# Softplus in two ScalarE operations, and a new table of places, in a fused Mamba and mixture-of-experts block

**Profiler page.** How to read it: one execution, slowest core, us unless ns; L and a number is a source line. 1 busy time by engine, 2 the same in 40 slices (tenths; PEclk the granted TensorE clock), 3 DMA queues, 4 the chain that set the end, 5 groups by cost and what they waited for, 6 DMA issues and landing times.

```text
span 4276.1 us, 58098 instructions
## 1 busy us (share of the span) xinstructions
PE 3526.6 (82%) x18160; PEld 2545.2 (60%) x18160; DVE 3719.1 (87%) x4584; ACT 3137.2 (73%) x5280; POOL 3641.0 (85%) x2205
## 2 busy tenths in 40 slices
PE   6677687989779898798978988898987889878986
PEld 2444465666556655467555774656755576557866
DVE  5999998998998989989899898979989898898931
ACT  6667576887758877689776887668876787768843
POOL 5999988999878989789988899889988889889831
PEclk8888797999979998899988999899998999989998
DMA  4433332656335654257543674436753466426656
GB/s 136 126 110 103 119 123 97 201 192 220 123 101 176 220 179 151 99 184 230 182 146 111 195 253 147 146 119 220 230 168 110 142 212 213 156 102 196 199 205 213
DMA packets 374654, 700.87 MB, mean 164 GB/s; under 512 B 31809, under 2 KB 205386, under 8 KB 370378
## 3 DMA queue, kind: packets, MB, share of 16 engines
q1 hardware_dynamic: 362058, 663.59, 46.9%
q0 software_dynamic: 12288, 33.57, 2.4%
HBM read 527.72 MB, written 169.35 MB: 163 GB/s over the span
## 4 chain that ended last, share of the span: by engine, by line
DVE 28%; PE 27%; issue 15%; POOL 14%; ACT 12%; DMA 4%; DVEq 0%; SPq 0%; another core or an unknown queue 0%; POOLq 0%; ACTq 0%
DVE h L1489 10%; DVE h L1486 7%; POOL drive L2016 7%; PE h_t L1259 5%; PE side L1293 5%; DVE y L1498 5%; ACT decay L1731 3%; POOL y L2034 3%; PE side L1434 2%; PE side L1426 2%; POOL drive L2022 1%; PE side L1277 1%; DVE stats L1553 1%; PE side L1300 1%; PE side L1397 1%
## 5 line engine op out<-in xcount | busy, mean ns | idle before, releaser
L2016 POOL TENSOR_TENSOR drive<-xu,b_row 128x1024 f32<-128x1024 f32 x960 | 2260.0, 2363 | 181.8 <-DVE h L1489 87.2
L1731 ACT ACTIVATE decay<-delta,neg_a 128x512 f32<-128x512 f32 x2048 | 1383.1, 691 | 468.9 <-DVE h L1489 286.1
L1259 PE MATMUL h_t<-ident,h 128*128 128x128 f32 x8192 | 1243.4, 298 | 455.3 <-DVE h L1489 178.4
L1259 PEld LDWEIGHTS h_t<-ident,h 128*128 128x128 f32 x8192 | 1039.3, 153 | 803.0 <-DVE y L1498 223.7
L1498 DVE SCALAR_TENSOR_TENSOR y<-h_t,c_col,y 128x512 f32<-128x512 f32 x1368 | 996.9, 729 | 119.1 <-PE h_t L1259 107.5
L2034 POOL TENSOR_TENSOR y<-y,scaled 128x512 f32<-128x512 f32 x616 | 785.3, 1275 | 80.8 <-ACT scaled L1752 80.3
L1489 DVE TENSOR_TENSOR_SCAN h<-decay,h,drive 128x512 f32<-128x512 f32 x512 | 652.8, 1275 | 15.7 <-ACT decay L1731 3.7
L1489 DVE TENSOR_TENSOR_SCAN h<-decay,drive 128x512 f32<-128x512 f32 x512 | 618.5, 1208 | 39.2 <-ACT decay L1731 24.2
L1486 DVE TENSOR_TENSOR_SCAN h<-decay,h,drive 128x512 f32<-128x512 f32 x448 | 571.8, 1276 | 39.6 <-ACT decay L1731 29.2
L1486 DVE TENSOR_TENSOR_SCAN h<-decay,drive 128x512 f32<-128x512 f32 x448 | 541.7, 1209 | 52.6 <-ACT decay L1731 32.5
L1752 ACT ACTIVATE scaled<-h_t,c_col 128x512 f32<-128x512 f32 x616 | 415.7, 675 | 65.5 <-PE h_t L1259 64.9
(11 more groups left out here) (304 smaller groups left out, 4337.7 us busy)
## 6 DMA issues: line engine op xcount, KB each, us to landing
expert_w<-in_w SPq DMA_DIRECT2D x344, 512.0 KB, 4.6
b_row<-b_dram SPq DMA_DIRECT2D x240, 512.0 KB
x_dram<-xu SPq DMA_DIRECT2D x16, 2048.0 KB, 10.1
delta_dram<-prep_work SPq DMA_DIRECT2D x60, 512.0 KB, 3.1
delta<-delta_dram SPq DMA_DIRECT2D x60, 512.0 KB, 5.3
ys_dram<-work SPq DMA_DIRECT2D x40, 512.0 KB, 6.6
work<-xs_dram SPq DMA_DIRECT2D x38, 512.0 KB, 5.2
prep_work<-xz_dram SPq DMA_DIRECT2D x32, 512.0 KB
```

The lines of the kernel that those rows point to most:

```text
L1259: t = pe.e.transpose(h_t[i % N_H_T][:, c * P:(c + 1) * P], its_h[:, c, :], ident[:, :])
L1731: act.e.activation(decay[:, i % N_DECAY, :], delta[:, c, its], ACT.Exp, scale=neg_a[:, c, w % 2, n:n + 1]).then_inc(decay_made, 1)
L2016: op = pool.e.tensor_tensor(drive[:, k % N_DRIVE, :], xu[:, w % 2, c, :], b_row[:, row % N_B_ROW, :], ALU.mult)
```

**Starting point.**

| what | value |
|---|---|
| median time | 4276.8 us |
| profiled execution: time, span | 4277.29 us, 4276.1 us |
| TensorE matmul busy | 3526.6 us (82%) |
| VectorE busy | 3719.1 us (87%) |
| ScalarE busy | 3137.2 us (73%) |
| GpSimd busy | 3641.0 us (85%) |
| chain that ended last, by engine | VectorE 28%, TensorE 27%, issue 15%, GpSimd 14%, ScalarE 12%, DMA 4% |

**Task.**

```python
def _ssm_branch(xz_half, z, conv_w, conv_b, Wx, Wdt, b_dt, A_log, Dp):
    x = jax.nn.silu(_causal_depthwise_conv(xz_half, conv_w, conv_b))
    dbc = x @ Wx.T
    delta = dbc[..., :DT_RANK]
    ...
    delta = jax.nn.softplus(delta @ Wdt.T + b_dt)
    A = -jnp.exp(A_log)
    dA = jnp.exp(delta[..., None] * A)
    bx = delta[..., None] * Bm[:, :, None, :] * x[..., None]
    ...
    def step(h, inp):
        dAi, bxi, ci = inp
        h = dAi * h + bxi
        return (h, jnp.einsum('ben,bn->be', h, ci))
    _, ys = jax.lax.scan(step, h0, (dA_t, bx_t, c_t))
    y = jnp.transpose(ys, (1, 0, 2)) + Dp * x
    return y * jax.nn.silu(z)
```

**Patch.** Before, softplus was `max(v, 0) + ln(1 + exp(-|v|))`: three ScalarE operations (`Abs`, `Exp`, `Ln`), then max and add on VectorE. Now it is `max(min(ln(1 + exp(v)), 17), v)`: two ScalarE operations (`Exp`, `Ln`), then min and max on VectorE. The tables `AT` and `BANK_USE` and the places of the first loads are new: most entries move by a few 256ths to a few steps. Two waits are new: `xn_copy` on the store of `xn` of the sequence before, and `x1_load` on the load before it.

```diff
-FIRST_EW = (-35810, -35806)
-B1_AT = -35788
-ZERO_AT = -35797
+FIRST_EW = (-35802, -35790)
+B1_AT = -35795
+ZERO_AT = -35775
...
-    "cw_store": [-35825, -35820, -35817, -35813, -35809, -35805, -35801, -35798],
...
+    "cw_store": [-35824, -35820, -35818, -35813, -35810, -35807, -35801, -35785],
...
-    "router_mm": [137, 295, 452, 611, 767, 923, 1072, 1175],
...
+    "router_mm": [136, 295, 452, 610, 767, 923, 1072, 1175],
...
+SOFT_MAX = 17.0
...
                     into = prep_half if w else delta[:, c, :]
-                    op = dve.e.scalar_tensor_tensor(out=into[:, half_of], in0=side[bank_of["dt_mm", index]][:, :],
-                                                    scalar=0.0, in1=log_parts[:, half_of], op0=ALU.max, op1=ALU.add)
+                    op = dve.e.scalar_tensor_tensor(out=into[:, half_of], in0=log_parts[:, half_of], scalar=SOFT_MAX,
+                                                    in1=side[bank_of["dt_mm", index]][:, :], op0=ALU.min, op1=ALU.max)
...
                     act.wait_ge(done["xn_turn"], nth("xn_turn", b, s, c))
+                    if b:
+                        act.wait_ge(done["xn_store"], 16 * nth("xn_store", b - 1))
...
-                    done_before = 2 * (nth("softplus", w, c, s) - 1)
-                    act.e.activation(log_part, side[bank_of["dt_mm", index]][:, :], ACT.Abs).then_inc(soft_step, 1)
-                    act.wait_ge(soft_step, done_before + 1)
-                    act.e.activation(log_part, log_part, ACT.Exp, scale=-1.0).then_inc(soft_step, 1)
-                    act.wait_ge(soft_step, done_before + 2)
+                    act.e.activation(log_part, side[bank_of["dt_mm", index]][:, :], ACT.Exp).then_inc(soft_step, 1)
+                    act.wait_ge(soft_step, nth("softplus", w, c, s))
                     op = act.e.activation(log_part, log_part, ACT.Ln, bias=1.0)
...
                     sp.wait_ge(x1_out[0], 16 * (b + 1))
+                    if b:
+                        sp.wait_ge(done["x1_load"], 16 * nth("x1_load", b - 1))
```

More of the change, by code:

```diff
@@ L34 @@
 PARTS = 256
-FIRST_EW = (-35810, -35806)
-B1_AT = -35788
-ZERO_AT = -35797
+FIRST_EW = (-35802, -35790)
+B1_AT = -35795
+ZERO_AT = -35775
 AT = {
-    "tok_load": [-35840, -35839, -35780, -35777, -35691, -35685, -35539, -35531, -35388, -35375, -35233, -35223,
-        -35078, -35069, -34919, -34913],
+    "tok_load": [-35840, -35839, -35780, -35778, -35689, -35683, -35544, -35531, -35388, -35377, -35231, -35225,
+        -35074, -35069, -34922, -34914],
     "const_load": [-35838, -35837, -35836, -35835, -35834, -35833, -35832, -35829, -35828, -35827, -35826],
@@ L49 @@
     "dt_bias_load": [-35831, -35830],
-    "tok_stats": [-256, -255, -253, -252, 25088, 25089, 27648, 27649, 87296, 87297, 93696, 93697, 151040,
-        151296, 159488, 159489, 216576, 216577, 224768, 225024, 283136, 283137, 288256, 288257, 349184, 349185,
-        352512, 352513, 414208, 414976, 418560, 418561, 526080, 526081, 526090, 526091, 526093, 526094, 526098,
+    "tok_stats": [-256, -255, -253, -252, 25088, 25089, 27648, 27649, 87040, 88064, 93952, 93953, 151296,
+        151297, 158464, 158720, 216832, 216833, 224260, 224768, 283904, 284160, 287490, 287491, 349696, 349697,
+        352257, 352258, 415744, 415745, 418560, 419328, 526081, 526082, 526089, 526090, 526093, 526094, 526098,
@@ L63 @@
[L63 to L69, removed]
@@ L97 @@
[L97 to L102, removed]
@@ L103 @@
[L103 to L106, removed]
[9 rows of a table removed]
-    "softplus": [-35810, -35809, -35808, -35807, -35806, -512, -511, -510, 16896, 19200, 19968, 19969, 21248,
[9 rows of a table removed]
@@ L126 @@
-    "delta": [-242, -241, -240, -239, -238, 0, 1, 2, 19456, 19457, 20480, 20481, 21760, 21761, 23296, 23552,
[9 rows of a table removed]
-    "x_store": [-35819, -35792, -35755, -35703, -35639, -35563, -35494, -35410, -35347, -35252, -35194, -35095,
-        -35037, -34940, -34886, -34786],
-    "b_store": [-35818, -35778, -35751, -35687, -35635, -35553, -35475, -35390, -35299, -35242, -35139, -35083,
-        -34991, -34939, -34843, -34768],
-    "b_row_load": [-35816, -35815, -35811, -35807, -35802, -35799, -35796, -35795, -35793, -35790, -35789,
[21 rows of a table removed]
@@ L478 @@
-    "out_store": [-35552, -35395, -35234, -35081, -34925, -34773, -34586, -34585, -34584],
-    "owners": [91136, 162560, 231680, 295424, 362752, 427264, 492800, 526106],
-    "take": [526122, 526123, 526124, 526125, 526126, 526127, 526128, 526132],
+    "tok_var": [-254, -251, 25344, 28160, 89088, 96256, 152064, 160257, 216834, 226816, 284416, 288000, 349952,
+        352768, 416000, 420864, 526083, 526092, 526095, 526100],
+    "neg_a": [-35819],
+    "tok_rstd": [-35840, -35839, 25344, 28160, 88576, 95744, 152064, 160512, 216576, 226304, 284672, 287745,
+        349696, 352768, 415744, 420352, 525825, 525829, 525832, 525833],
@@ new lines @@
+    "tok_apply": [-35840, -35839, -35838, -35837, 26112, 26113, 28672, 28673, 89857, 91904, 98305, 98560,
+        153344, 153600, 160258, 160259, 217088, 219648, 227584, 227585, 284928, 284929, 288512, 289024, 350976,
+        351232, 353280, 353281, 416256, 416257, 421632, 421633, 525568, 525569, 525572, 525573, 525580, 525581,
+        525587, 525588],
+    "xn_turn": [1536, 1537, 1538, 1539, 26368, 26369, 29440, 29441, 92672, 93696, 99840, 100096, 154114, 154115,
+        160769, 160770, 219906, 220928, 228098, 228099, 285184, 286208, 289536, 289537, 351744, 351745, 353792,
+        353793, 416768, 417792, 422144, 422145],
@@ new lines @@
+    "cw_make": [-35838, -35836, -35835, -35834, 2048, 4608, 6144, 7680],
+    "xn_copy": [-35836, -35835, -35834, -35832, 26880, 28928, 28929, 29440, 92930, 93952, 100096, 100097,
+        154880, 155136, 160768, 161024, 220416, 221186, 228098, 228609, 285440, 286976, 289280, 289281, 351233,
+        352512, 354048, 354049, 417536, 418048, 422144, 422145],
+    "d_make": [-35837],
+    "cw_store": [-35824, -35820, -35818, -35813, -35810, -35807, -35801, -35785],
+    "proj": [1540, 1541, 1542, 1543, 1544, 1545, 1546, 1547, 29952, 29953, 32001, 32256, 34304, 35072, 36864,
[4 rows of a table added]
@@ new lines @@
+    "d_store": [-35808],
+    "xz_copy": [-35833, -35830, -35828, -35826, -35824, -35823, -35822, -35820, 30208, 30209, 32768, 32769,
[5 rows of a table added]
+    "tap": [-250, -249, -248, -247, -246, -245, -244, -243],
+    "d_load": [-35806, -35557, -35404, -35253, -35095, -34934, -34780, -34718],
+    "xn_store": [-35784, -35762, -35662, -35527, -35355, -35189, -35044, -34907],
+    "xz_store": [-35825, -35823, -35822, -35821, -35774, -35764, -35763, -35759, -35661, -35653, -35649, -35645,
+        -35526, -35519, -35515, -35507, -35369, -35364, -35360, -35353, -35215, -35209, -35207, -35199, -35057,
+        -35053, -35049, -35040, -34902, -34897, -34894, -34885],
@@ new lines @@
+    "silu_x": [-35816, -35814, 11008, 38913, 73216, 110080, 138753, 170752, 204800, 238592, 271616, 304128,
+        337152, 369408, 403460, 435456, 468993],
+    "dbc_mm": [1548, 1549, 1550, 1551, 11520, 13056, 15104, 15105, 39424, 39425, 40960, 40961, 76800, 76801,
[4 rows of a table added]
+    "dbc_copy": [-35813, -35812, 15104, 15105, 39680, 41728, 77824, 78080, 111616, 113152, 139520, 142336,
+        174848, 179968, 205058, 206848, 242688, 248320, 272640, 274176, 307456, 313600, 337922, 340481, 371712,
+        378112, 404480, 405248, 437760, 444416, 469248, 470273],
@@ new lines @@
+    "c_turn": [1552, 1561, 15106, 17152, 41728, 41729, 79872, 80128, 117760, 117761, 143360, 148992, 176642,
+        186624, 207104, 208384, 244995, 249856, 274433, 275456, 309760, 315136, 338432, 341760, 375296, 379904,
+        406017, 406018, 441600, 448512, 472576, 472577],
+    "c_copy": [-35811, 512, 16896, 16897, 41984, 41985, 79872, 79873, 117760, 117761, 143360, 148992, 177408,
+        186624, 207104, 207872, 246272, 250369, 274944, 275456, 310016, 315648, 338176, 341760, 375040, 380416,
+        405760, 405761, 441345, 448512, 472832, 472833],
@@ new lines @@
+    "dt_mm": [1553, 1554, 1555, 1556, 1557, 1558, 1559, 1560, 15360, 17153, 19456, 19968, 20480, 20481, 22272,
[9 rows of a table added]
+    "softplus": [-35810, -35809, -35808, -35807, -512, -511, 0, 1, 15616, 19200, 19968, 19969, 21504, 21505,
[9 rows of a table added]
+    "delta": [-242, -241, -240, -239, -238, -237, -236, -235, 16896, 19456, 20224, 20225, 22272, 22273, 23552,
[9 rows of a table added]
+    "x_store": [-35819, -35793, -35754, -35709, -35640, -35560, -35492, -35408, -35350, -35251, -35179, -35094,
+        -35039, -34940, -34865, -34782],
+    "b_store": [-35817, -35792, -35753, -35691, -35629, -35539, -35483, -35383, -35310, -35233, -35151, -35072,
+        -35016, -34925, -34855, -34783],
@@ new lines @@
+    "b_row_load": [-35816, -35814, -35812, -35811, -35805, -35803, -35799, -35798, -35797, -35796, -35794,
[21 rows of a table added]
```

(98 more changed lines are left out.)

106 lines of the change are left out of this document (9 added, 97 removed), and 682 rows, old and new, of tables (AT, BANK_USE).

**Estimate beforehand.** VectorE was taken to set the pace where the change acts. From 4276.8 us, 14 us for the softplus led to about 4263 us and about 8 us for better order to 4255 us; range 4222 to 4284 us, 8 times in 10.

**Effect.** Run time went down by 1.4%.

The changed kernel takes 4216.87 us (median of 4 runs, 4210.12 to 4219.96) against 4277.65 us for the kernel before: ratio 0.9859, 95% interval 0.9837 to 0.988. It is faster by 1.4%, some 60 us, where 22 us were predicted, and outside the predicted range. The ratios and their intervals are taken over all runs of a comparison, so that they can differ a little from the ratio of the medians beside them.

A forecast was written before the change was run, and what follows sets the result against it.

The forecast's parts named there:

- VectorE sets the pace and ScalarE is mostly ahead: Middle stretch of 500 us: VectorE busy 447.51 us, ScalarE 373.94 us, so work taken off ScalarE mostly becomes idle time.
- the softplus is worth little, wherever it stands: VectorE's waits for ScalarE: 25 us at most from the shorter softplus, 14 us counted after part is given back.
- the prediction's own rule: VectorE's delta operation: each of 19 waits behind softplus shrinks by about 0.6 us, 11 us.
- a third of VectorE's waits for decays stands behind a softplus, 14 us: Before scans: of 68 decay waits, 23 taken to stand behind a softplus, each 0.6 us shorter, 14 us.
- the new places win 2% of VectorE's idle time, 8 us: Middle: 2% of VectorE's 52.49 us idle per stretch, over eight stretches, won by better order, about 8 us.
- pieces move by little and so the effect is little: Side work throughout: the new places move nearly every piece by little; about 8 us was counted for better order.
- the two new waits were met long before: The two new waits are for transfers of a sequence earlier and should have been met long before; no cost counted.
- VectorE's operation keeps its cost, and that 75.6 us leave ScalarE: Softplus: VectorE's operation keeps shape and cost; 128 Abs operations at 591 ns, 75.6 us, leave ScalarE.
- The way to the other side: Before scans: side work bursts on ScalarE lengthen decay waits by a third, 30 us, about 4293 us; slower given 0.12.

**Why the prediction was wrong.**

**Main cause.** The kernel is 60 us faster (4277.65 to 4216.87 us), and this is mostly the new places of the side work, alone and together with the shorter softplus. With the new places alone the kernel took 4246.32 us against 4273.14 us (0.9937), with the new softplus alone 4268.33 us (0.9983), with both 0.9859. That makes some 27 us for the places, some 7 us for the softplus and some 26 us that appear only with both, the last good to some 13 us either way. All of it is idle time of VectorE: its busy time stayed (3719.1 and 3720.5 us), its waits fell from 516.7 to 456.5 us. The waits for ScalarE's decays and softplus fell by 50.0 us, those for TensorE's turned tiles by 28.1 us, and those for GpSimd's drive grew by 16.6 us. The granted clock of the span was 0.911 before and 0.914 after, and TensorE was busy 17.1 us less; no run parts this from the new order, so a part of the fall at the turned tiles may be the clock's. The prediction had 14 us for the softplus and 8 us for the places.

**That VectorE sets the pace and ScalarE is mostly ahead: right for the old places.** There the operation taken off ScalarE made it 75.5 us less busy, and the kernel became some 7 us faster; ScalarE's idle time before decays rose from 468.9 to 500.2 us.

**That the softplus is worth little, wherever it stands: wrong, the first step that failed.** The prediction priced it by the waits of the trace before, 11 us behind softplus and 14 us behind decays, less some given back. In the old places its 14 us were at the far edge of what was measured there (7 us, 1 to 14 us). In the new places the same edit is worth some 33 us: with the three old operations put back there, the kernel took 4246.32 us (0.9937). A price read from the waits before the change holds for the order before it. With the old softplus in the new order VectorE waited for it 42 times, before 19 times. By the prediction's own rule 42 waits at 0.6 us would be 25 us, and the waits for softplus fell by 24.3 us there (48.7 to 24.4 us).

**That a third of VectorE's waits for decays stands behind a softplus, 14 us: wrong.** It was taken, not read. Of the 100.1 us (the prediction counted 89.7 of them and left out the scans' third form), 2.5 us have a softplus as the last other work of ScalarE ahead of the late decay. 27.9 us stand behind the experts' Gelu and 23.4 us behind the Silu of `x`. Stretches of ScalarE, and of VectorE, in the kernel before show one:

```profile
1532.47 0.71 ACT L1752 ACTIVATE y<-h_t,c_col 128x512 f32<-128x512 f32 x1
1533.20 1.28 ACT L1975 ACT_TABLE_LOAD   x1
1534.49 1.48 ACT L1975 ACTIVATE work<-work 128x1536 f32<-128x1536 f32 x1
1536.00 1.28 ACT L1977 ACT_TABLE_LOAD   x1
1537.29 0.69 ACT L1776 ACTIVATE xu<-side,chan_sb 128x512 f32<-128x512 f32 x1
1537.88 1.90 ACT L1731 ACTIVATE decay<-delta,neg_a 128x512 f32<-128x512 f32 x3
```

```profile
1535.05 0.73 DVE L1498 SCALAR_TENSOR_TENSOR y<-h_t,c_col,y 128x512 f32<-128x512 f32 x1
1538.59 1.22 DVE L1489 TENSOR_TENSOR_SCAN h<-decay,drive 128x512 f32<-128x512 f32 x1 [2.82 <-ACT decay L1731]
```

From 1533.20 to 1537.88 us ScalarE makes no decay (L1975 is the Gelu, L1977 the load that brings the earlier functions back); the finished ones are used up, and the scan at 1538.59 us has waited 2.82 us. This is what a better place can win: with the new places alone the waits behind the Silu fell from 23.4 to 15.3 us, those behind the Gelu did not fall (27.9 and 34.1 us).

**That the new places win 2% of VectorE's idle time, 8 us: wrong, the largest miss.** The 2% had no row behind it. Alone the places gave some 27 us, spread over the run: the first direction of the scan took 12.7 us less after a start 7.5 us later, the lead was 19 us halfway and 31 us at the last scan. VectorE's waits for turned tiles fell from 107.5 to 80.5 us and those for decays from 100.1 to 71.0 us, while those for GpSimd's drive rose from 31.9 to 47.4 us. What TensorE did just before it turned the late tile tells of the first. Behind `dbc_mm`, a piece of its side work, the waits went from 13.8 to 2.9 us, behind another, `xs_turn`, from 11.5 to 3.1 us and behind `proj` from 7.1 to 0.8 us, while those behind `conv_mm`, the convolution, rose from 25.9 to 33.8 us. So the places took waits away at some pieces and made more at others.

**That pieces move by little and so the effect is little: wrong.** The order of the DMA queue also moves by little. Yet with that order and the two new waits brought into the old places of the engines, beside the new softplus, the kernel was slower by 1.2% than the kernel before, 4334.3 us against 4283.86 us, and by 1.4% than with the new softplus alone. With the new places on the engines up to step 940 of 2048 and the old ones behind it, under the new queue order, the kernel took 4285.75 us (1.001): it lost the lead of 26.2 us that it had halfway. With the queue going over to its old order at the same step it kept its lead, 23.0 us halfway and 24.5 us at the last scan (4246.83 us, 0.9918).

**That the two new waits were met long before: right as far as the runs show.** These last two kernels both have them, and no trace shows an engine or the queue held up by either.

**That VectorE's operation keeps its cost, and that 75.6 us leave ScalarE: right in the main.** The delta operation took 681 ns before and 680 ns after (medians). The Exp out of PSUM took 592 ns where the Abs had taken 591 ns, so what is gone is an operation of 631 ns out of SBUF, and ScalarE was busy 78.2 us less.

**The way to the other side** was that the new order puts bursts of side work ahead of decays, so that the waits for them grow by 30 us. It did not come about: these waits fell from 100.1 to 68.8 us.

**Why the two parts are worth more together.** In the new order more operations of VectorE come due close behind a softplus, and the shorter softplus takes these waits away: of the 28.0 us by which VectorE's waits fell from the new places alone to both parts, 24.3 us are waits for softplus. That is read from two traces. A test of it gives a mixed answer. With an extra 0.63 us operation of ScalarE ahead of each softplus the kernel took 4247.9 us (0.9919) and the waits for softplus were back at 49.1 us. With the operation behind each softplus, where it lengthens the way to `delta` above all for the 28 pieces of 128 that follow another piece directly, it took 4242.25 us (0.9911), the same within the intervals; the waits for softplus were 34.9 us, and those for decays rose from 68.8 to 80.8 us. Both cost some 0.5% against the changed kernel, 22 to 26 us. So in the new order both the way to `delta` and ScalarE's time around softplus are short, where in the old order ScalarE's time was mostly spare. Which neighbours make it so was not tried, nor was the new order of the engines with the old order of the queue.

**What to carry to other kernels.**

In a program of in-order engines and one in-order DMA queue that are scheduled by hand, measure an edit of the work and the new order each alone, and then together: here they made 7, 27 and 60 us. The waits of a trace price an edit in the order that the trace has; where the order changes with the edit, such a price is no bound, and the waits have to be counted anew in the new order. Change the order of the transfers together with that of the engines: here the queue's new order with the engines' old one was worse than neither.

Before a share of waits is put down to an operation, list what the late engine did just before each of them: here 51 of 100 us stood behind long functions between two table loads, and 2.5 us behind the operation in question.

**What the runs showed of the hardware.**

Abs, Exp and Ln ran back to back in the kernel before:

```profile
1643.83 0.59 ACT L1830 ACTIVATE prep_work<-side 128x512 f32<-128x512 f32 x1
1644.45 0.63 ACT L1832 ACTIVATE prep_work<-prep_work 128x512 f32<-128x512 f32 x1
1645.11 0.63 ACT L1834 ACTIVATE prep_work<-prep_work 128x512 f32<-128x512 f32 x1
```

No table load stands between Exp and Ln, so taking Abs out saved its own time and no load. The Trainium skill, page "ScalarE: Activation LUTs", section "Table sets: the hidden batching unit", says that one set holds both exp and ln; the trace agrees.

The table load itself took 1.28 us, and the operation behind it started 0.01 us after its end (1533.20 + 1.28 = 1534.48, next start 1534.49). The same page, section "What ACT_TABLE_LOAD costs", gives some 1283 ns for the load, with which the trace agrees, and some 1380 ns more for a drain at every switch of sets. Here ScalarE's rows leave no room for a further 1.4 us around either load (the one above starts 0.02 us after the end of the operation ahead of it, 1532.47 + 0.71), and the measurement decides for this kernel.

An operation on 512 columns from SBUF to SBUF took about the same time on 64 partitions (627 ns, the extra Abs) as on 128 (631 ns, Exp and Ln). Out of PSUM, Abs and Exp on 128 partitions took 591 and 592 ns.
